# A transformer stack on eight cores: the last layer's five tiles get an order of calls of their own

## The chip, the cores and the metric

The kernel runs on the 8 cores of one Trainium2 chip, with the same program on each core. The cores do not talk to each other. The time is the device time of the slowest core in microseconds (us). Before the change the median of 3 runs is 628.17 us (628.15 to 628.49).

Each core has TensorE (PE) for products, VectorE (DVE), ScalarE (ACT) and GpSimd (POOL) for the element work, and SyncE (SP), which issues transfers. Each engine works through its own list of instructions in order; semaphores make one wait for another.

## The reference

The input is 4 sequences of 1024 tokens with 128 features, in float32. Cut to what matters:

```
x = layernorm(x + causal_attention(x))              # one head, 128 wide
y = x
for i in range(6):                                  # 6 layers
    q, k, v = split(shift(y) @ Wqkv[i])             # 16 heads of 64
    q = rotary(l2norm(q) * qs) ; k = rotary(l2norm(k) * ks)
    o = local_attention(q, k, v)                    # windows of 32, look back one window, factor 8
    y = o @ Wo[i] + y
    n = layernorm(shift(y)) * g + b
    a, gate = split(n @ W1[i] + b1[i])
    y = (a * gelu(gate)) @ W2[i] + b2[i] + y
x = layernorm(x + y)
```

`shift` moves half of the features by one token.

## The kernel before

**Tiles and stages.** Each core takes 640 tokens of one sequence, which are 5 tiles of 128 tokens (two cores share a sequence and overlap by 256 tokens, so no layer needs an exchange). With 6 layers there are 30 pairs of layer and tile, counted T = 0 to 29; T = 25 to 29 are the last layer. The first attention is a prologue of about 40 us. Then come the tiles. For each of them the helpers are:

- `fetch` splits the input in a high and a low part (ACT, then DVE); `project_k`, `project_q` and `values` multiply it by the weights in three products per half (PE lines 625 to 627). `square_k`, `square_q` (ACT 863, 868), `sum_k`, `sum_q` (DVE 1083, 1088), `floor_k`, `floor_q` and `norm_k`, `norm_q` (POOL 472, 477) make the inverse lengths.
- `rotate_*0` and `rotate_*1` (DVE 1051, 1055) multiply by the rotary tables, `add_k` and `add_q` (POOL 481, 485) add the parts, `scale_k` (DVE 1101) and `scale_q` (POOL 490) apply the lengths. `turn_k` and `turn_q` transpose on PE (604), `copy_k` and `copy_q` bring the result back (ACT 886, 846).
- `scores` (PE 661, 665), `top` (DVE 1106), `lower` (PE 676), `exps` (ACT 911), `total` and `inverse` (DVE 1117, 1122) make the softmax. `turn_p`, `copy_p`, `weigh` (PE 686), `share` (DVE 1128), `turn_o`, `copy_o`, `outputs` (PE 695) and `add_x` (DVE 1133) finish the attention. `copy_v` (ACT 892, DVE 1112) writes V, which SP moves into the block layout `vbd` with 16 transfers per tile (line 407).

**Feed-forward chunks.** It goes by chunks of two, two and one tiles; f = 15, 16 and 17 are those of the last layer. The chain is `shift` (DVE 1139), `mean` (PE 703), `centre`, `squares` (POOL 495), `variance`, `add_eps`, `deviation` (POOL 501), `diagonal`, `spread` (PE 716), `normed` (DVE 1165), `gain` (ACT 920), `low_part` (DVE 1170), `up` (PE 729 to 731, three groups), `gates` with Gelu (ACT 928), `hidden` (DVE 1175), `down` (PE 740) and `add_y` (DVE 1182). Exp and Gelu need different tables on ACT, so the trace shows table loads between `exps` and `gates`. After the last layer `last_turn`, `last_sum`, `last_deviation` and `last_normed` make the final layer norm.

**What sets the order.** Each engine had a loop `for s in STEPS`. Its body is a fixed list of calls, each with an offset: `at_tile(s - 18, scores, 0)` calls `scores(T, 0)` for T = s - 18, where that is a tile. `at_chunk` and `at_weights` do the same for chunks and for the pieces of the next layer's weights. So within one pass each engine runs one fixed sequence, and every tile meets the same sequence. The loops are unrolled when the program is built.

**What ties the tiles together.** Most buffers exist once or twice. PSUM has 8 banks: q uses 0 and 1, k uses 2 and 3, scores, `weigh` and the layer norm share 4 and 5, and the transposes and `values` take 6 and 7 in turn. `scores(T+1)` therefore waits until `share(T)` has read banks 4 and 5. The feed-forward uses banks 2, 3 and 0 for `up` and 2 for `down`. A tile of the next layer can be fetched once `add_y` of the chunk that holds its tokens is done: tiles 27 and 28 wait for `add_y(13)`, tile 29 waits for `add_y(14)`.

Of the kernel before, what the change touches and what calls it, by code (L numbers as in the profile page):

```python
# [56 lines left out]
def build(nc, t):  # L57
    ctx = ExitStack()
    with ctx:
# [318 lines left out]
        with nc.Block() as block:  # L378
# [50 lines left out]
            def _(pool):  # L429
# [95 lines left out]
            @block.tensor
            def _(pe):
# [258 lines left out]

            @block.scalar
            def _(act):
# [144 lines left out]
                for s in STEPS:  # L932
                    at_tile(s - 24, next_wo)
                    at_tile(s - 21, fetch_one_of, 4)
                    at_chunk(s - 22, next_ff)
# [27 lines left out]
                    at_tile(s - 20, fetch_one_of, 0)  # L963

            @block.vector
            def _(dve):
# [374 lines left out]
```

## Time and profile before

| | |
|---|---|
| median of 3 runs | 628.17 us |
| profiled execution | 628.61 us |
| its span, first to last instruction, slowest core (3) | 626.8 us |
| spans of all cores | 623.7 to 626.8 us |
| busy: PE, DVE, POOL, ACT | 567.3, 505.2, 467.0, 413.0 us |
| mean granted TensorE clock of the cores | 0.964 to 0.974 |

How to read it: a share of busy time is an average over the whole span, so the time line and the windows are needed to see the end by itself. Times in the rows are in us from the first instruction. A row of the time line gives start, duration, engine, line, operation, what is written from what, and a count where equal instructions follow each other; in brackets stands the idle time of that engine before it, and who ended it. Rows that follow each other on an engine overlap by some 0.1 us. The granted clock is 1.00 at 2.4 GHz and 0.50 at 1.2 GHz.

### The profile page before, as it was taken

The page shows a single profiled execution, that of the slowest core. Times are in us where ns is not written, and L with a number is a line of the kernel's source. Part 1 is how long each engine was busy: PE and PEld are TensorE (multiplying, and loading weights), DVE is VectorE, ACT ScalarE, POOL GpSimd, SP SyncE. Part 2 cuts the span into 40 slices and gives each one's busy share as a digit, 9 for nine tenths or more (in the row PEclk, how much of TensorE's full clock was granted, in tenths as well). Part 3 has the DMA queues.
Part 4 walks back from the last instruction along what each step waited for, and adds up shares of the span by engine and source line. Part 5 has one row for each costly group of instructions (what it writes and reads, how often), then busy time and mean ns, then how long its engine had stood idle before and what let it go on. Part 6 is the DMA issues. An engine that isn't in the chain of part 4 may idle for free.

```text
span 626.8 us, 17685 instructions; the slowest of 8 cores (623.7 to 626.8 us)
## 1 busy us (share of the span) xinstructions
PE 567.3 (91%) x6675; PEld 469.9 (75%) x6675; DVE 505.2 (81%) x872; ACT 413.0 (66%) x696; POOL 467.0 (75%) x234
## 2 busy tenths in 40 slices
PE   4955899999999999999999999999999999999774
PEld 2644688788788878888788888788787787887563
DVE  0758999899888798988898998897988898987334
ACT  3613676868778867778857688777778677776321
POOL 7447898877888877898877888877888876777001
PEclk9977999999999999999999999999999999999985
DMA  7320433254433344343363334243332223221200
GB/s 213 113 84 24 111 91 101 75 114 105 107 82 100 81 111 116 91 101 82 80 120 108 87 100 103 70 118 107 93 93 50 69 70 97 72 57 44 52 1 21
DMA packets 34590, 55.09 MB, mean 88 GB/s; under 512 B 9806, under 2 KB 14156, under 8 KB 34508
## 3 DMA queue, kind: packets, MB, share of 16 engines
q1 hardware_dynamic: 31258, 50.45, 31.8%
q10 hardware_dynamic: 3250, 3.52, 1.9%
q8 instruction: 55, 0.90, 0.6%
q14 instruction: 27, 0.22, 0.1%
HBM read 22.14 MB, written 0.33 MB: 36 GB/s over the span
## 4 chain that ended last, share of the span: by engine, by line
PE 44%; POOL 22%; DVE 16%; issue 13%; ACT 2%; DMA 1%; SPq 1%; DVEq 0%; POOLq 0%
PE ps L604 9%; POOL rn L477 7%; POOL rn L472 7%; PE ps L665 6%; POOL t L490 5%; PE ps L695 4%; DVE t L1055 3%; PE ps L686 3%; PE ps L625 3%; PE ps L740 3%; PE ps L627 2%; PE ps L626 2%; DVE t L1051 2%; PE ps L729 2%; DVE ss L1083 2%
## 5 line engine op out<-in xcount | busy, mean ns | idle before, releaser
L472 POOL TENSOR_TENSOR rn<-ss,half 128x16 f32<-128x16 f32 x30 | 87.3, 2910 | 19.4 <-DVE ss L1092 17.8
L477 POOL TENSOR_TENSOR rn<-ss,half 128x16 f32<-128x16 f32 x30 | 87.1, 2904 | 9.8 <-DVE ss L1096 9.8
L1051 DVE TENSOR_TENSOR t<-ps,rot 128x1024 f32<-128x1024 f32 x60 | 73.2, 1219 | 16.8 <-ACT sq L863 14.6
L485 POOL TENSOR_TENSOR t<-t 128x1024 f32<-128x1024 f32 x30 | 71.1, 2369 | 19.8 <-DVE t L1055 19.7
L481 POOL TENSOR_TENSOR t<-t 128x1024 f32<-128x1024 f32 x30 | 73.2, 2439 | 13.2 <-DVE t L1055 13.1
L1055 DVE TENSOR_TENSOR t<-ps,rot 128x512 f32<-128x512 f32 x120 | 76.6, 680 | 0.0
L604 PE MATMUL ps<-ident,t 128*128 128x128 f32 x480 | 64.2, 276 | 8.4 <-POOL t L490 7.9
L886 ACT COPY kpad<-ps 64x512 f32<-64x512 f32 x120 | 69.7, 581 | 3.0 <-PE ps L604 0.8
L604 PEld LDWEIGHTS ps<-ident,t 128*128 128x128 f32 x480 | 53.6, 141 | 20.3 <-POOL t L490 12.3
L665 PE MATMUL ps<-kpad,qT 128*32 128x128 f32 x1920 | 64.9, 276 | 0.0
L625 PE MATMUL ps<-wqk_lo,xs_hi 128*128 128x512 f32 x120 | 54.2, 451 | 11.2 <-DVE xs_lo L1032 11.2
L686 PEld LDWEIGHTS ps<-vbd,pT 128*32 128x32 f32 x1920 | 52.4, 112 | 13.6 <-issue 13.6
L686 PE MATMUL ps<-vbd,pT 128*32 128x128 f32 x1920 | 60.3, 279 | 2.5 <-DMA vbd<-vsb 1.4
L665 PEld LDWEIGHTS ps<-kpad,qT 128*32 128x32 f32 x1920 | 48.8, 109 | 16.3 <-issue 16.3
L490 POOL TENSOR_TENSOR t<-t,rn 128x1024 f32<-128x1024 f32 x30 | 57.1, 1904 | 4.6 <-POOL rn L477 0.4
L695 PEld LDWEIGHTS ps<-oT,wo 128*128 128x128 f32 x480 | 58.2, 192 | 1.6 <-issue 0.9
L695 PE MATMUL ps<-oT,wo 128*128 128x128 f32 x480 | 58.5, 275 | 0.7 <-ACT oT L846 0.7
L846 ACT COPY pT<-ps 128x512 f32<-128x512 f32 x60 | 32.3, 591 | 36.0 <-PE ps L604 35.8
L846 ACT COPY oT<-ps 128x512 f32<-128x512 f32 x60 | 32.2, 590 | 30.2 <-PE ps L604 30.2
L911 ACT ACTIVATE prob<-ps 128x512 f32<-128x512 f32 x60 | 35.9, 598 | 23.1 <-PE ps L676 22.8
L1106 DVE TENSOR_REDUCE nmax<-ps 128x8 fp32r<-128x512 f32 x60 | 41.2, 686 | 10.8 <-PE ps L665 9.8
L627 PE MATMUL ps<-wqk_hi,xs_hi 128*128 128x512 f32 x120 | 48.0, 400 | 0.0
(133 smaller groups left out, 1427.9 us busy)
## 6 DMA issues: line engine op xcount, KB each, us to landing
vbd<-vsb SPq DMA_DIRECT2D x480, 64.0 KB, 2.0
raw<-in_wqkv SPq DMA_DIRECT2D x18, 512.0 KB, 4.1
rot<-in_rot SPq DMA_DIRECT2D x6, 640.0 KB, 4.8
wo<-in_wo ACTq DMA_DIRECT2D x5, 512.0 KB, 4.1
raw<-in_w SPq DMA_DIRECT2D x6, 341.0 KB, 3.2
qk_sc<-in_qk_sc SPq DMA_DIRECT2D x6, 128.0 KB, 6.2
w<-in_w ACTq DMA_DIRECT2D x5, 128.0 KB
t<-in_xT SPq DMA_DIRECT2D x1, 512.0 KB, 4.2
```

The lines of the kernel that those rows point to most:

```text
L472: nc.gpsimd.tensor_tensor(rn[:, T % 2, 1, :], ss[:, T % 2, 1, :], half[:, :], ALU.pow).then_inc(k_norm, 1)
L477: nc.gpsimd.tensor_tensor(rn[:, T % 2, 0, :], ss[:, T % 2, 0, :], half[:, :], ALU.pow).then_inc(q_norm, 1)
L481: nc.gpsimd.tensor_tensor(t1[:, 1, :], t1[:, 1, :], t2[:, 1, :], ALU.add).then_inc(k_added, 1)
L485: nc.gpsimd.tensor_tensor(t1[:, 0, :], t1[:, 0, :], t2[:, 0, :], ALU.add).then_inc(q_added, 1)
L490: nc.gpsimd.tensor_tensor(by_head(t1[:, 0, :]), by_head(t1[:, 0, :]), per_head(rn[:, T % 2, 0, :]), ALU.mult).then_inc(q_ready, 1)
L604: mm = nc.tensor.transpose(ps[:, bank, m * P:(m + 1) * P], src[:, o:o + P], ident[:, :])
L625: nc.tensor.matmul(ps[:, bank, :], xs_hi[:, T % 2, :], lo, start=True, stop=False)
L665: mm = nc.tensor.matmul(ps[w * WIN:(w + 1) * WIN, 4 + j, (m % 4) * P:(m % 4 + 1) * P], qT[:, T % 2, m, w * WIN:(w + 1) * WIN], kpad[:, m, ...
L686: mm = nc.tensor.matmul(ps[w * WIN:(w + 1) * WIN, 4 + m // 4, (m % 4) * P:(m % 4 + 1) * P], pT[:, m, w * WIN:(w + 1) * WIN], vbd[:, T % 2, ...
L695: mm = nc.tensor.matmul(ps[:, 1, 0:P], wo[:, m, :], oT[:, m, :], start=(m == 0), stop=(m == PAIRS - 1))
L1051: nc.vector.tensor_tensor(by_head(t1[:, g, :]), src, cos, ALU.mult).then_inc(done, 1)
L1055: nc.vector.tensor_tensor(by_head(t2[:, g, :])[:, :, e:e + DH // 2], src[:, :, DH // 2 - e:DH - e], sin, ALU.mult).then_inc(done, 1)
```

## The change

No operation, buffer or semaphore changes. The loop over `STEPS` is cut on every engine. In front of it stands a written list of calls, then a shorter loop for the tiles between, then a second written list. `at_tile`, `at_chunk` and `at_weights` now pass only the tiles 3 to 24, the chunks 3 to 14 and the weights of layers 2 to 4. The core of the diff, with the lists of the end (those of the start are left out, as are those of ScalarE before tile 25):

```diff
-            if 0 <= T < ALL:
+            if 3 <= T < ALL - 5:
                 piece(T, *which)
...
-                for s in STEPS:
+                rest_of_first(); add_k(0); add_q(0); norm_k(0); norm_q(0)
...
+                for s in range(89, 102):
                     at_tile(s - 81, add_k)
...
+                add_k(21); add_q(21); norm_k(21); norm_q(21); scale_q(21)
+                split_weights(5, K_PIECE); add_k(22); add_q(22); norm_k(22); squares(11)
+                deviation(11); norm_q(22); scale_q(22); add_k(23); split_weights(5, Q_PIECE)
+                add_q(23); norm_k(23); squares(12); deviation(12); norm_q(23)
+                scale_q(23); add_k(24); split_weights(5, W1_PIECE); add_q(24); norm_k(24)
+                norm_q(24); scale_q(24); norm_k(25); split_weights(5, V_PIECE); add_q(25)
+                add_k(25); squares(13); deviation(13); norm_q(25); scale_q(25)
+                add_k(26); norm_k(26); add_q(26); norm_q(26); scale_q(26)
+                norm_k(27); add_k(27); squares(14); add_q(27); deviation(14)
+                norm_q(27); scale_q(27); norm_k(28); add_k(28); add_q(28)
+                squares(15); deviation(15); norm_q(28); scale_q(28); add_k(29)
+                norm_k(29); norm_q(29); add_q(29); scale_q(29); squares(16)
+                deviation(16); squares(17); deviation(17); last_deviation(15); last_deviation(16)
...
             @block.tensor
...
+                scores(25, 0); turn_o(24, 0); turn_o(24, 1); scores(25, 1); up(13, 2)
+                lower(25, 0); lower(25, 1); values(26, 0); values(26, 1); outputs(24)
+                turn_p(25, 0); turn_p(25, 1); down(13); turn_k(26, 0); weigh(25)
+                project_k(27); project_q(27, 0); turn_q(26, 0); turn_k(26, 1); project_q(27, 1)
+                turn_q(26, 1); scores(26, 0); turn_o(25, 0); scores(26, 1); turn_o(25, 1)
+                lower(26, 0); project_k(28); mean(14); values(27, 0); values(27, 1)
+                variance(14); lower(26, 1); outputs(25); turn_p(26, 0); turn_p(26, 1)
+                spread(14); project_q(28, 0); turn_k(27, 0); turn_k(27, 1); weigh(26)
+                project_q(28, 1); turn_q(27, 0); turn_q(27, 1); up(14, 0); up(14, 1)
+                turn_o(26, 0); scores(27, 0); scores(27, 1); turn_o(26, 1); up(14, 2)
+                lower(27, 0); lower(27, 1); outputs(26); down(14); values(28, 0)
+                values(28, 1); mean(15); project_k(29); variance(15); turn_p(27, 0)
+                turn_k(28, 0); project_q(29, 0); spread(15); turn_p(27, 1); turn_k(28, 1)
+                project_q(29, 1); weigh(27); turn_q(28, 0); turn_q(28, 1); scores(28, 0)
+                turn_o(27, 0); scores(28, 1); values(29, 0); turn_o(27, 1); lower(28, 0)
+                lower(28, 1); values(29, 1); up(15, 0); turn_p(28, 0); turn_p(28, 1)
+                outputs(27); turn_k(29, 0); weigh(28); turn_q(29, 0); turn_k(29, 1)
+                up(15, 1); scores(29, 0); turn_o(28, 0); turn_o(28, 1); up(15, 2)
+                lower(29, 0); turn_q(29, 1); outputs(28); scores(29, 1); mean(16)
+                down(15); lower(29, 1); variance(16); turn_p(29, 0); turn_p(29, 1)
+                spread(16); weigh(29); up(16, 0); turn_o(29, 0); turn_o(29, 1)
+                up(16, 1); outputs(29); up(16, 2); mean(17); last_turn(15)
+                variance(17); down(16); spread(17); up(17, 0); up(17, 1)
+                up(17, 2); down(17); last_turn(16); last_turn(17)
...
             @block.scalar
...
+                copy_q(28, 1); gain(15); copy_o(27, 0); copy_v(29, 0); copy_o(27, 1)
+                exps(28, 0); exps(28, 1); gates(15, 0); copy_p(28, 0); copy_p(28, 1)
+                copy_k(29, 0); copy_q(29, 0); copy_k(29, 1); gates(15, 1); copy_o(28, 0)
+                copy_o(28, 1); gates(15, 2); copy_q(29, 1); exps(29, 0); exps(29, 1)
+                copy_p(29, 0); copy_p(29, 1); gain(16); copy_o(29, 0); copy_o(29, 1)
+                gates(16, 0); gates(16, 1); gates(16, 2); gain(17); gates(17, 0)
...
             @block.vector
...
+                floor_k(26); rotate_q1(26); top(25, 0); top(25, 1); sum_q(26)
+                copy_v(26, 1); hidden(13, 0); hidden(13, 1); hidden(13, 2); scale_k(26)
+                floor_q(26); total(25); add_x(24); add_y(13); fetch_one_of(27, 2)
...
+                floor_k(29); rotate_k0(29); inverse(27); rotate_k1(29); share(27)
+                sum_q(29); rotate_q0(29); rotate_q1(29); top(28, 0); floor_q(29)
+                top(28, 1); low_part(15); scale_k(29); copy_v(29, 1); total(28)
+                inverse(28); share(28); top(29, 0); hidden(15, 0); hidden(15, 1)
+                add_x(27); add_x(28); shift(16); hidden(15, 2); centre(16)
+                top(29, 1); add_y(15); add_eps(16); diagonal(16); normed(16)
+                total(29); inverse(29); low_part(16); share(29); add_x(29)
+                shift(17); hidden(16, 0); centre(17); hidden(16, 1); hidden(16, 2)
+                add_eps(17); diagonal(17); normed(17); add_y(16); low_part(17)
```

The old order of PE at the same place, from the loop's body, was `turn_q(28)`, `up(15,0)`, `up(15,1)`, `scores(28,0)`, `turn_o(27)`, `scores(28,1)`, `up(15,2)`, `lower(28,0)`, `outputs(27)`, `down(15)`, `values(29)`, `lower(28,1)`, `turn_p(28)`, `turn_k(29)`, `weigh(28)`, `turn_q(29)`, `scores(29,0)`, `turn_o(28)`, `scores(29,1)`, `lower(29,0)`, `outputs(28)`, `mean(16)`, `lower(29,1)`, `variance(16)`, `turn_p(29)`, `spread(16)`, `weigh(29)`, `up(16,0)`, `up(16,1)`, `turn_o(29)`, `up(16,2)`, `outputs(29)`, `down(16)`, `last_turn(15)`, `mean(17)`.

## Rows read from the trace of the kernel before

**Rows 1.** The page, busy time of each engine, its share of the span, instructions

```profile
PE 567.3 (91%) x6675; PEld 469.9 (75%) x6675; DVE 505.2 (81%) x872; ACT 413.0 (66%) x696; POOL 467.0 (75%) x234
```

**Rows 2.** Windows: length, busy PE, PEld, DVE, ACT, POOL, clock, DMA share, GB/s

```profile
489.70:587.00 97.30, 92.69 (x1232) 77.74 (x1231) 81.17 (x134) 66.79 (x114) 67.89 (x32) 1.00 0.28 69
588.40:605.60 17.20, 13.04 (x127) 11.49 (x128) 6.55 (x15) 6.21 (x11) 1.31 (x2) 0.80 0.02 5
605.60:626.80 21.20, 9.29 (x41) 7.48 (x39) 8.27 (x36) 1.98 (x5) 3.07 (x5) 0.61 0.05 15
```

**Rows 3.** Time line of TensorE: `project_k(27)`, `scores(26,0)`, `scores(27,0)`

```profile
521.33 0.50 PE L625 MATMUL ps<-wqk_lo,xs_hi 128*128 128x512 f32 x1 [0.26 <-DVE xs_lo L1032]
...
529.44 0.39 PE L661 MATMUL ps<-maskw,identb 128*128 128x512 bf16 x1 [0.38 <-DVE on L1128]
...
547.15 0.39 PE L661 MATMUL ps<-maskw,identb 128*128 128x512 bf16 x1
```

**Rows 4.** Time line from `scores(28,0)` to `scores(29,0)`, TensorE and ScalarE

```profile
566.38 0.39 PE L661 MATMUL ps<-maskw,identb 128*128 128x512 bf16 x1
...
571.49 1.28 ACT L911 ACT_TABLE_LOAD   x1
572.78 0.60 ACT L911 ACTIVATE prob<-ps 128x512 f32<-128x512 f32 x1
...
575.43 0.38 PE L676 MATMUL ps<-nmax,identr 128*128 128x512 f32 x1
...
579.16 1.96 PE L686 MATMUL ps<-vbd,pT 128*32 128x128 f32 x64
...
582.52 0.39 PE L661 MATMUL ps<-maskw,identb 128*128 128x512 bf16 x1 [0.38 <-DVE on L1128]
```

**Rows 5.** Groups of VectorE by line, 484 to 587 us: count, busy, mean ns, idle

```profile
L1055 DVE TENSOR_TENSOR t<-ps,rot 128x512 f32<-128x512 f32 x20 | 12.8, 680 | 0.0
L1051 DVE TENSOR_TENSOR t<-ps,rot 128x1024 f32<-128x1024 f32 x10 | 12.2, 1220 | 2.2 <-ACT sq L863 2.1
L1106 DVE TENSOR_REDUCE nmax<-ps 128x8 fp32r<-128x512 f32 x12 | 8.3, 688 | 4.6 <-PE ps L665 4.4
```

**Rows 6.** Time line of the end, from `outputs(28)` to the products of chunk 17

```profile
586.42 1.95 PE L695 MATMUL ps<-oT,wo 128*128 128x128 f32 x16
...
595.57 3.64 PE L686 MATMUL ps<-vbd,pT 128*32 128x128 f32 x64 [0.72 <-DVE ysh L1165]
...
599.33 1.23 DVE L1128 TENSOR_TENSOR on<-ps,rden 128x1024 f32<-128x1024 f32 x1 [2.38 <-PE ps L686]
...
600.63 1.28 ACT L928 ACT_TABLE_LOAD   x1 [4.14 <-PE ps L731]
...
603.51 2.02 PE L695 MATMUL ps<-oT,wo 128*128 128x128 f32 x16 [0.66 <-ACT oT L846]
...
606.87 0.48 DVE L1182 SCALAR_TENSOR_TENSOR xT<-ps,vec,yT 128x256 f32<-128x256 f32 x1 [1.01 <-PE ps L740]
607.27 0.21 DVE L1139 COPY ysh<-yT 64x128 f32<-64x128 f32 x1
...
613.19 0.48 PE L729 MATMUL ps<-xn_hi,w_lo 128*128 128x128 f32 x1 [1.67 <-DVE xn_lo L1170]
...
616.52 0.35 PE L731 MATMUL ps<-xn_hi,w_hi 128*85 128x128 f32 x1
```

**Rows 7.** Time line of SP: the 16 moves of V of tile 28

```profile
557.08 10.75 SPq L407 DMA_DIRECT2D vbd<-vsb  x16
```

**Rows 8.** Windows of 2 us around the falls of the clock, columns as in rows 2

```profile
586.00:588.00 2.00, 2.00 (x24) 1.88 (x17) 0.69 (x1) 0.60 (x1) 0.00 (x0) 1.00 0.26 59
588.00:590.00 2.00, 0.97 (x7) 0.66 (x5) 0.87 (x3) 0.00 (x0) 0.00 (x0) 1.00 0.22 53
...
592.00:594.00 2.00, 1.20 (x9) 0.96 (x8) 1.74 (x4) 1.07 (x2) 0.70 (x1) 0.82 0.00 0
...
608.00:610.00 2.00, 0.66 (x4) 0.38 (x3) 0.44 (x2) 0.00 (x0) 0.61 (x2) 1.00 0.00 0
```

More of the change, by code:

```diff
@@ new lines, in _ @@
+                weigh(3); turn_q(4, 0); turn_q(4, 1); scores(4, 0); turn_o(3, 0)
+                turn_o(3, 1); scores(4, 1); lower(4, 0); outputs(3); values(5, 0)
+                values(5, 1); mean(1); lower(4, 1); project_k(6); variance(1)
+                turn_p(4, 0); turn_p(4, 1); project_q(6, 0); turn_k(5, 0); turn_k(5, 1)
+                spread(1); project_q(6, 1); weigh(4); turn_q(5, 0); turn_q(5, 1)
+                up(1, 0); up(1, 1); scores(5, 0); turn_o(4, 0); turn_o(4, 1)
+                scores(5, 1); up(1, 2); lower(5, 0); outputs(4); down(1)
@@ new lines, in _ @@
+                spread(2); project_q(8, 1); weigh(6); turn_q(7, 0); turn_q(7, 1)
+                up(2, 0); up(2, 1); scores(7, 0); turn_o(6, 0); turn_o(6, 1)
+                scores(7, 1); up(2, 2); lower(7, 0); outputs(6); down(2)
+                values(8, 0); values(8, 1); mean(3); lower(7, 1); project_k(9)
+                variance(3); turn_p(7, 0); turn_p(7, 1); project_q(9, 0); turn_k(8, 0)
+                turn_k(8, 1); spread(3); project_q(9, 1); weigh(7); turn_q(8, 0)
+                turn_q(8, 1); up(3, 0); up(3, 1)
@@ new lines, in _ @@
+                turn_q(24, 1); scores(24, 0); turn_o(23, 0); turn_o(23, 1); scores(24, 1)
+                lower(24, 0); outputs(23); project_k(26); mean(13); lower(24, 1)
+                values(25, 0); values(25, 1); variance(13); turn_p(24, 0); project_q(26, 0)
+                turn_p(24, 1); turn_k(25, 0); spread(13); turn_k(25, 1); project_q(26, 1)
+                weigh(24); turn_q(25, 0); turn_q(25, 1); up(13, 0); up(13, 1)
+                scores(25, 0); turn_o(24, 0); turn_o(24, 1); scores(25, 1); up(13, 2)
@@ new lines, in _ @@
+                sum_k(5); top(4, 1); floor_k(5); sum_q(5); add_x(3)
+                floor_q(5); shift(1); fetch_one_of(6, 1); centre(1); copy_v(5, 1)
+                scale_k(5); add_eps(1); total(4); diagonal(1); next_rot(9)
+                inverse(4); normed(1); rotate_k0(6); rotate_k1(6); low_part(1)
+                share(4); rotate_q0(6); rotate_q1(6); top(5, 0); sum_k(6)
+                top(5, 1); hidden(1, 0); hidden(1, 1); floor_k(6); hidden(1, 2)
+                sum_q(6); add_x(4); add_y(1); fetch_one_of(7, 2); floor_q(6)
@@ new lines, in _ @@
+                hidden(2, 0); hidden(2, 1); floor_k(8); hidden(2, 2); sum_q(8)
+                add_x(6); add_y(2); floor_q(8); shift(3); fetch_one_of(9, 4)
+                centre(3); copy_v(8, 1); scale_k(8); add_eps(3); total(7)
+                diagonal(3); inverse(7); normed(3); rotate_k0(9); rotate_k1(9)
+                low_part(3); share(7); rotate_q0(9); rotate_q1(9); top(8, 0)
+                sum_k(9); top(8, 1); hidden(3, 0); hidden(3, 1); floor_k(9)
+                hidden(3, 2); sum_q(9); add_x(7)
```

197 lines of the change are left out of this document (178 added, 19 removed).

## The prediction

> **What bounds the kernel now.** I read first the busy shares, then the busy time by stretch, then the time line of the last 140 us engine by engine, and last the granted clock at the end. TensorE is busy 91% of the span, VectorE 81% [rows 1]. From 489.70 to 587.00 us, where tiles 25 to 29 still follow each other, TensorE is busy 92.69 of 97.30 us at full clock [rows 2]: since no operation is removed, an order that keeps TensorE fed can gain at most the idle 4.61 us there, plus work that it carries into a later gap. After 588.40 the picture is another: TensorE is busy 13.04 of 17.20 and 9.29 of 21.20 us, at a mean clock of 0.80 and 0.61 [rows 2]. There each engine waits for the one before it, and the end is set by a chain of single operations.
>
> **Where the change begins.** I wrote the old loop out as its sequence of calls and compared it with the new lists, engine by engine. The new lists for the first three tiles are the old sequence, call for call; so are the loops between. The first call in another place is a weight rounding on ScalarE, `round_weights(5, K_PIECE)`, one tile later and still four tiles ahead of its use; then come `add_k(23)` on GpSimd, `floor_q(24)` on VectorE and `project_q(25,0)` on TensorE, at about 485 us. What comes before costs nothing either way. SP's list is untouched; its moves of V start when both halves of V are copied, so they shift with `copy_v`. The profiled execution took 628.61 us around its span of 626.8; the median of the runs is 628.17, and I take the sum off that.
>
> **Tiles 25 to 27.** I lay the new lists out by hand with the traced durations, each call starting when its engine is free and its last input is there. The order spreads things thinner at first. `down(13)` stands behind `turn_p(25,1)`, and `add_y(13)` behind `scale_k(26)`, `total(25)` and `add_x(24)`; so I get `add_y(13)` at 523.7 to 524.1, and behind it `fetch(27)`, 0.6 us on ScalarE and 0.6 on VectorE; `project_k(27)` starts at 525.4 instead of 521.33 [rows 3]. It was the next work of TensorE; now `turn_k(26,0)` and `weigh(25)` (0.5 + 1.9 us) stand ahead of it and only 0.5 us stays empty. `scores(26,0)` comes at 530.05 instead of 529.44 [rows 3]: a loss of 0.6. For `scores(27,0)` I get 548.4 instead of 547.15 [rows 3], 0.5 of it only because `turn_o(26,0)` now goes ahead of it.
>
> **Tile 28.** `up(15,0)` and `up(15,1)` stood between `turn_q(28,1)` and `scores(28,0)` and go behind it. But `scores(28,0)` also needs `share(27)`, which I get at 564.75 to 566.0, so it starts at 566.05 against 566.38 [rows 4]: a gain of 0.3, and TensorE is empty for 0.9 us.
>
> **From scores(28,0) to scores(29,0).** These 16.14 us (566.38 to 582.52) [rows 4] are the largest change. Before, `outputs(27)`, `down(15)` and both `values(29)` stood ahead of `lower(28,1)` (575.43) [rows 4]. Now VectorE does `sum_q(29)` and `rotate_q0(29)` (1.2 each), `rotate_q1(29)` (two of 0.68), then both maxima (0.69 each) [rows 5]; the second ends at 571.25. `lower(28,1)` ends at 571.7, `exps(28,1)` (0.60) at 572.6. ScalarE then has a table load of 1.28 [rows 4] and `gates(15,0)` of about half a us ahead of `copy_p(28)`, which ends at 575.45. TensorE meanwhile does `up(15,0)`, `turn_p(28)` to 574.3, `outputs(27)` (1.79) to 576.1, `turn_k(29,0)` (0.55), `weigh(28)` (1.9) to 578.5, `turn_q(29,0)`, `turn_k(29,1)` and `up(15,1)` (0.54 + 0.50 + 0.72) to 580.3. `share(28)` (1.23) is done at 579.85. GpSimd's `scale_q(29)` ends at 577.8, since both norms now come ahead of `add_q(29)`; it is not last. So `scores(29,0)` starts at 580.3 against 582.52: **-2.2 us**. The bounds of this term: if TensorE never waited, the 4.61 us of [rows 2] would go, and 2.4 us of work more, since `up(15,2)`, `down(15)` and `turn_q(29,1)` now stand behind `scores(29,0)`: a gain of 7.0; if nothing is recovered from tile 27 it stays 1.25 late. I take the middle one, because the waits that I can name (share, the table load) are in the rows.
>
> One price in this stretch is disputed. Before, the load at 571.49 has no idle time ahead of it, and `exps(28,0)` starts at 572.78: a switch costs 1.29 us [rows 4]. The Trainium skill (ScalarE: Activation LUTs, What ACT_TABLE_LOAD costs) puts a switch to another set at 2.66 us, since a drain of 1.38 us comes on top of the load. By it the two switches of this stretch (before `gates(15,0)` and before `exps(29,0)`) would add some 2.0 us, an estimate. The trace does not agree with that here; it decides, and the rule is a rival below.
>
> **From scores(29,0) to weigh(29).** To the end of `outputs(28)` both orders have 5.85 us of TensorE work (582.52 to 588.37) [rows 4, 6]. Then `scores(29,1)`, `mean(16)` and `down(15)` come ahead of `lower(29,1)`, while the chain of chunk 16 (shift, mean, centre, squares, deviation, spread) runs beside it; I get 7.2 us to `weigh(29)`, as before (588.37 to 595.57). No gain and no loss.
>
> **weigh(29) itself.** It took 3.64 us at half clock; `weigh(28)` took 1.96 at full clock [rows 4, 6]. The clock fell after a stretch in which TensorE was busy 0.97 of 2 us from 588 on and 1.20 of 2 from 592 on, where the fall lies [rows 8]. In the new order scores, mean, `down(15)`, lower, variance, the turns and spread fill about 5.8 of those 7.2 us, which is nearer to the rows at full clock (2.00 of 2 us from 586 on) [rows 8] than to those. I take full clock: **-1.7 us**; the bounds are 0 and -1.7.
>
> **From share(29) to shift(17).** Before: 599.33 to 607.27, 7.94 us [rows 6]. In it `up(16,0)` and `up(16,1)` delay `turn_o(29,0)` by 0.5; the table load at 600.63 and `gates(16,0)` delay `copy_o(29)` by 0.2 to 0.6; `shift(17)` stands behind `add_y(16)`, which itself waited 1.01 us for `down(16)` [rows 6], so it comes 1.4 us after the end of `add_x(29)`. In the new order the two `turn_o` go ahead of `up(16,1)`, the two `copy_o` ahead of the gates, `add_x(29)` and `shift(17)` ahead of all of chunk 16. What is left: share 1.23, turns 1.1, the second copy 0.6, outputs 2.02 [rows 6], `add_x` 0.29 and some 0.3 of gaps: 5.5 us. **-2.4 us.** `down(16)` now stands ahead of `spread(17)` and delays it by some 0.25: **+0.25**. From `normed(17)` on both lists are the same.
>
> **Sum.** -2.2 - 1.7 - 2.4 + 0.25 = -6.05 us; 628.17 - 6.05 = **622.1 us**.
>
> **Rivals.**
> *The clock stays half for weigh(29)* on the core that ends last: 623.8. For it: every core shows a fall at that place. Against it: the added work. Chance 0.20.
> *The last feed-forward chunk too runs at full clock.* TensorE was busy 0.66 of 2 us from 608 on [rows 8], and the mean clock of the last 21 us is 0.61 [rows 2]; `down(16)` now lies in that gap. The 18 products of chunk 17 took 3.68 us at half clock (613.19 to the end of the last at 616.87) [rows 6]; at full clock they would take half of it: -1.8, 620.3. Chance 0.12.
> *TensorE is fed nearly without gaps* and the first term is -7.0: 617.3. Chance 0.05.
> *Nothing is recovered:* tiles 28 and 29 stay 1.25 late and `weigh(29)` stays slow; only the last stretch gains: 628.17 + 1.25 - 2.15 = 627.3, no difference. For it: TensorE was 95% busy before, and my own layout loses in tiles 25 to 27. Chance 0.13.
> *A switch of ScalarE's tables costs more than its row.* If the engine stood for one more load length (1.29) at each of the two switches, `copy_p(28)` would wait all of it and `exps(29,0)` the 0.7 beyond its margin of 0.6: 2.0 us, 624.1. The Trainium skill's figure above would do the same. Against it: the row at 571.49 and the one behind it. Chance 0.02.
> *Slower, by way of the next layer's input.* VectorE must pass `copy_v(26,1)`, three `hidden(13)`, `scale_k(26)`, `total(25)` and `add_x(24)` before `add_y(13)`. I let only 1.1 us of waiting be felt among them. VectorE's waits for TensorE's results in the rows of the end are 1.01 and 2.38 us [rows 6]; six waits of 1.5 one after another make 9, so 7.9 more, and nothing behind `project_k(27)` on TensorE goes on: 628.17 - 6.05 + 7.9 = 630.0. It turns the sign once `project_k(27)` starts after about 531.5. The same head-of-line wait could come from `copy_v(29,0)`, now ahead of `exps(28)` on ScalarE: it needs tile 28's move of V, whose issue alone took 10.75 us [rows 7], so about 569 to 570.5 in the new order, just when the copy is due. Chance 0.10.
>
> **How the numbers follow.** The forecast of 622.1 (620.9 to 623.3) has 0.38. Below 626.9, faster by more than the 0.2% that can be told from no change here, lie all cases but the last two kinds: 0.38 + 0.20 + 0.12 + 0.05 + 0.02 = 0.77. Within 0.2%: 0.13. Slower by over 0.2%: 0.10. The range from 618.5 to 627.5 leaves out the slower rival and most of the gap-free one.
>
> **What would show it.** `project_k(27)` later than 521.33 by about 4 us with TensorE still fed; `scores(29,0)` near 580; `weigh(29)` at about 1.96 us; `copy_o(29)` ahead of the last table load; `shift(17)` right behind `add_x(29)`. It is wrong if the body (up to `scores(29,0)`) moves by more than 2 us from what I give, or if TensorE's clock falls before `weigh(29)`.

## The result and the profile after

The changed kernel takes 622.41 us (median of 4 runs, 622.03 to 623.52) where the kernel before takes 628.16 (628.14 to 628.49): ratio 0.991, 95% interval 0.9893 to 0.9927. The forecast was 622.1, its own range 620.9 to 623.3. The total is right. Four of the steps behind it are not, and the start, which it put at nothing, moved too; these misses cancel, as the rows show. Some executions, of the kernel before too, had one die at a lower clock and took 7 to 13% longer; every number here leaves them out.

The page after: span, and busy time of each engine (answers to [rows 1]; the profiled execution took 622.78 us).

```profile
span 621.0 us, 17685 instructions; the slowest of 8 cores (617.1 to 621.0 us)
PE 568.1 (91%) x6675; PEld 468.6 (75%) x6675; DVE 506.8 (82%) x872; ACT 413.5 (67%) x696; POOL 467.4 (75%) x234
```

The work is the same; TensorE is as busy as before. The three stretches of [rows 2] in the kernel after, core 0, with the end of the last one moved to the new span (length, busy PE, PEld, DVE, ACT, POOL, clock, DMA share, GB/s):

```profile
489.70:587.00 97.30, 93.09 (x1202) 76.49 (x1200) 81.28 (x131) 65.60 (x113) 70.85 (x34) 1.00 0.29 71
588.40:605.60 17.20, 14.53 (x173) 12.14 (x172) 9.19 (x22) 7.32 (x13) 1.87 (x4) 1.00 0.01 2
605.60:621.00 15.40, 6.30 (x34) 5.11 (x33) 7.12 (x31) 1.98 (x5) 2.52 (x4) 0.64 0.08 21
```

In the first stretch hardly anything changes (92.69 us busy before). In the second TensorE has 14.53 us of work instead of 13.04, and the clock is 1.00 instead of 0.80. The third is 15.40 us long instead of 21.20. So on this core the gain shows behind 588 us; what the body gained is hidden there by a late start.

The time line after, core 0, answers to [rows 3], [rows 4] and [rows 6]: `project_k(27)`, `scores(26,0)`, `scores(27,0)`, `scores(28,0)`, `scores(29,0)`; `outputs(28)`, the load and `exps(29,0)`; `weigh(29)`, `share(29)`, the last load, `outputs(29)`, `add_x(29)`, `shift(17)`, `down(16)`, `spread(17)` and the first product of chunk 17.

```profile
528.24 0.50 PE L646 MATMUL ps<-wqk_lo,xs_hi 128*128 128x512 f32 x1
...
532.45 0.38 PE L682 MATMUL ps<-maskw,identb 128*128 128x512 bf16 x1
...
551.02 0.38 PE L682 MATMUL ps<-maskw,identb 128*128 128x512 bf16 x1
...
569.79 0.38 PE L682 MATMUL ps<-maskw,identb 128*128 128x512 bf16 x1 [0.85 <-issue]
...
582.93 0.39 PE L682 MATMUL ps<-maskw,identb 128*128 128x512 bf16 x1
...
586.55 1.95 PE L716 MATMUL ps<-oT,wo 128*128 128x128 f32 x16
587.41 1.28 ACT L1000 ACT_TABLE_LOAD   x1
588.70 0.60 ACT L1000 ACTIVATE prob<-ps 128x512 f32<-128x512 f32 x1
...
595.21 1.95 PE L707 MATMUL ps<-vbd,pT 128*32 128x128 f32 x64 [0.72 <-DVE ysh L1346]
...
597.28 1.23 DVE L1309 TENSOR_TENSOR on<-ps,rden 128x1024 f32<-128x1024 f32 x1 [0.63 <-issue]
...
600.40 1.28 ACT L1017 ACT_TABLE_LOAD   x1
600.52 2.02 PE L716 MATMUL ps<-oT,wo 128*128 128x128 f32 x16 [0.16 <-ACT oT L935]
602.59 0.29 DVE L1314 TENSOR_TENSOR yT<-ps,xT 128x128 f32<-128x128 f32 x1 [4.08 <-PE ps L716]
602.91 0.22 DVE L1320 COPY ysh<-yT 64x128 f32<-64x128 f32 x1
605.14 1.53 PE L761 MATMUL ps<-gl,w 128*128 128x256 f32 x6
606.51 0.38 PE L737 MATMUL ps<-sqc,ones 128*128 128x128 f32 x2
608.56 0.33 PE L750 MATMUL ps<-xn_hi,w_lo 128*128 128x128 f32 x1 [1.67 <-DVE xn_lo L1351]
```

Core 0, which ends last after, is late long before the new order begins: its first `weigh` starts at 78.06 us where core 3 of the kernel before has 76.58. Its `project_k(25)` starts at 486.67 against 485.36. Counted from there, in us, as the steps of the prediction go (before is core 3; core 3 of the kernel after agrees with core 0 within 0.15 us in every part but the start):

| part | before | after | difference | forecast |
|---|---|---|---|---|
| start to `project_k(25)` | 485.36 | 486.67 | +1.31 | 0 |
| to `scores(29,0)` | 97.16 | 96.26 | -0.90 | -2.2 |
| to the end of `outputs(28)` | 5.85 | 5.57 | -0.28 | 0 |
| to `weigh(29)` | 7.20 | 6.71 | -0.49 | 0 |
| to `share(29)` | 3.76 | 2.07 | -1.69 | -1.7 |
| to `shift(17)` | 7.94 | 5.63 | -2.31 | -2.4 |
| to the first product of chunk 17 | 5.92 | 5.65 | -0.27 | +0.25 |
| to VectorE's last row | 11.26 | 10.09 | -1.17 | 0 |
| sum | | | -5.80 | -6.05 |

One loss does not show in these two cores, because it lies ahead of `project_k(25)` in part. `top(22,0)` to `top(24,0)` takes 37.9 us on all eight cores before and 38.5 to 38.8 after. In that stretch ScalarE issues the three transfers of `next_ff(11)`, weights of the next layer, at another place: between `copy_p(22,1)` and `square_k(24)`, and no longer ahead of `copy_v(23,0)`. The last of the three and `square_k(24)`, kernel after, core 0:

```profile
469.95 0.47 ACTq L318 DMA_DIRECT2D vec<-in_vec  x1
470.52 1.03 ACT L952 ACTIVATE sq<-ps 128x1024 f32<-128x1024 f32 x1 [0.79 <-issue]
```

Before, `square_k(24)` has no idle time ahead of it. No run moves these transfers alone, so that they cause the 0.7 us is not shown.

The clock around the places where it fell before [rows 8], kernel after, core 0 (columns as there):

```profile
590.00:592.00 2.00, 2.00 (x12) 1.60 (x10) 1.33 (x3) 0.00 (x0) 0.61 (x1) 1.00 0.00 0
592.00:594.00 2.00, 1.51 (x13) 1.28 (x13) 0.76 (x3) 1.07 (x2) 0.70 (x1) 1.00 0.00 0
...
606.00:608.00 2.00, 0.90 (x6) 0.57 (x4) 0.97 (x3) 0.70 (x2) 0.00 (x0) 1.00 0.00 0
```

From 590 to 592 us TensorE now has no empty time, and the clock holds. `weigh(29)` runs at full clock on all eight cores (1.95 us); before, five of eight had it wholly or mostly at half clock.

### The profile page after: what moved, and what is told of

Same layout as the page of the kernel before. It is cut to its first block, busy times and chain, and to the rows that moved or that the text cites. A ratio compares the mean times of both kernels' runs of the same rounds, so it can differ in the third digit from the quotient of the medians.

```text
span 621.0 us, 17685 instructions; the slowest of 8 cores (617.1 to 621.0 us)
## 1 busy us (share of the span) xinstructions
PE 568.1 (91%) x6675; PEld 468.6 (75%) x6675; DVE 506.8 (82%) x872; ACT 413.5 (67%) x696; POOL 467.4 (75%) x234
## 4 chain that ended last, share of the span: by engine, by line
PE 45%; POOL 24%; DVE 15%; issue 11%; ACT 3%; DMA 1%; SPq 0%; DVEq 0%; POOLq 0%; ACTq 0%
PE ps L625 10%; POOL rn L476 7%; POOL rn L471 7%; PE ps L686 6%; POOL t L489 5%; PE ps L716 4%; PE ps L646 3%; PE ps L761 3%; DVE t L1236 3%; PE ps L707 3%; PE ps L648 3%; PE ps L647 3%; DVE t L1232 2%; DVE ss L1264 2%; PE ps L750 2%
## 5 line engine op out<-in xcount | busy, mean ns | idle before, releaser
L476 POOL TENSOR_TENSOR rn<-ss,half 128x16 f32<-128x16 f32 x30 | 87.1, 2904 | 13.7 <-DVE ss L1277 13.7
L625 PE MATMUL ps<-ident,t 128*128 128x128 f32 x480 | 66.1, 278 | 6.9 <-POOL t L489 5.9
L707 PE MATMUL ps<-vbd,pT 128*32 128x128 f32 x1920 | 58.6, 274 | 1.8 <-DVE ysh L1346 1.7
L707 PEld LDWEIGHTS ps<-vbd,pT 128*32 128x32 f32 x1920 | 50.9, 110 | 12.1 <-issue 10.7
```

The lines of the kernel that those rows point to most:

```text
L476: nc.gpsimd.tensor_tensor(rn[:, T % 2, 0, :], ss[:, T % 2, 0, :], half[:, :], ALU.pow).then_inc(q_norm, 1)
L625: mm = nc.tensor.transpose(ps[:, bank, m * P:(m + 1) * P], src[:, o:o + P], ident[:, :])
L707: mm = nc.tensor.matmul(ps[w * WIN:(w + 1) * WIN, 4 + m // 4, (m % 4) * P:(m % 4 + 1) * P], pT[:, m, w * WIN:(w + 1) * WIN], vbd[:, T % 2, ...
```

## The experiments

Three theories, each with a rival, came out of this. **Terms:** the tail and the body each bring what their rows say. **Standing copies:** the body gained less than laid out because VectorE and GpSimd hold each other up. **Clock:** it hangs on how TensorE is fed, and decides `weigh(29)`, the last chunk and also which core is last. Differences below are to the kernel before that ran beside (628.26 to 628.45 us).

**1. Tail alone.** Old order up to `weigh(29)`, new behind it.

```diff
-                weigh(29); up(16, 0); up(16, 1); turn_o(29, 0); turn_o(29, 1); up(16, 2)
+                weigh(29); up(16, 0); turn_o(29, 0); turn_o(29, 1); up(16, 1)
...
-                gates(16, 0); copy_o(29, 0); copy_o(29, 1)
+                copy_o(29, 0); copy_o(29, 1); gates(16, 0)
```

> The old order up to weigh(29), the new order only behind it (turn_o ahead of up(16,1), copy_o ahead of the gates, add_x(29) and shift(17) ahead of chunk 16, down(16) behind variance(17)). Theory of terms: the prediction's third term stands by itself. On core 3 share(29) to shift(17) went from 7.94 to 5.63 us with the whole change, so -2.3; weigh(29) stays at half clock on the core that ends last (3.6 us). If the last chunk then still runs at half clock the time is 628.2 - 2.3 = 625.9; if it runs at full clock, about 1.2 less, 624.7. Rival (the tail gains only because TensorE's clock is up when it comes to it, which the earlier order brings): under 1 us, 627.2 to 628.

Measured: 623.99 us (623.80 to 624.98), ratio 0.9936 (0.9922 to 0.995). `share(29)` to `shift(17)` is 5.63 us, as with the whole change; chunk 17 to the end 9.59 and 10.03 us on cores 3 and 0 (11.26 before). `weigh(29)` is still 3.48 and 2.94 us there. The rival falls: the tail needs nothing from the earlier order, and by itself brings back the last chunk's clock in part, as the whole change does.

**2. Body alone.** New order up to `weigh(29)`, old behind it (the diff above the other way round).

> The new order up to weigh(29), the old order behind it. Theory of terms, by differences read on core 3: up to scores(29,0) -0.9, to the end of outputs(28) -0.3, to weigh(29) -0.5, weigh(29) itself -1.7 at full clock: -3.4, so 624.8; the last stretch as before (share(29) to shift(17) 7.9 us, or 7.5 where the clock is up), the last chunk at half clock. Rival (the gains overlap, since an earlier weigh(29) only waits for the same chunk 16): 627 or more.

Measured: 625.45 us (624.67 to 625.99), ratio 0.9955 (0.9941 to 0.9968). `weigh(29)` takes 1.95 us, `share(29)` to `shift(17)` 7.51, chunk 17 to the end 11.26 on cores 0 and 3. The rival falls and the terms show in the rows; the time gained 2.8 us of the 3.4. Runs 1 and 2 together gain 7.1, more than the 5.8 of the whole change: in the profiled runs the core that ends last starts `project_k(25)` at 485.44 and 485.08 us, not at 486.67. That `weigh(29)` ran at full clock and the last chunk did not says that the two falls of the clock are separate matters.

**3. Old order up to tile 27.** New only from `scores(28,0)` on.

> The old order up to tile 27, the new order only from scores(28,0) on (on VectorE from sum_k(29), on ScalarE from gain(15), on GpSimd from add_k(29)). Theory: the new order of tiles 25 to 27 loses time: scores(28,0) came 2.1 us later, counted from project_k(25), while the stretch from scores(28,0) to scores(29,0) gained 3.0. On VectorE shift(13) took 2.17 us for its first copy beside add_k(25) on GpSimd (0.29 before), squares(13) 1.60 beside scale_k(25) (0.61 before), shift(14) 1.36 (0.21 before). With the old order there, the loss goes: 622.4 - 2.1 = 620.3 or a little less (up(15,0) and up(15,1) no longer stand ahead of scores(28,0)); the three operations are back at 0.29, 0.61 and 0.21. Rival (TensorE's work is the same sum, and what tiles 25 to 27 give up is only what tile 28 gets back): 622.4, no difference from the whole change.

Measured: 619.55 us (619.12 to 620.27), ratio 0.986 (0.9843 to 0.9876): faster than the whole change by 2.9. `top(24,0)` to `top(25,0)` is 17.37 us again (19.84 with the whole change), and `shift(13)` takes 0.28 us for a copy. The rival falls: what tiles 25 to 27 lose does not come back at tile 28.

**4. The prologue filled.** The first 40 us are the same in both kernels, yet there core 0 of the kernel after lost its time. Ten microseconds of the prologue, cores 0 and 7 (columns as in [rows 2]):

```profile
core 0 of [0, 1, 2, 3, 4, 5, 6, 7], span 621.0 us
...
40.00:50.00 10.00, 7.98 (x25) 6.27 (x25) 2.41 (x6) 2.86 (x5) 1.06 (x3) 0.50 0.18 66
...
core 7 of [0, 1, 2, 3, 4, 5, 6, 7], span 617.1 us
...
40.00:50.00 10.00, 6.17 (x26) 4.37 (x25) 4.77 (x9) 5.48 (x10) 1.77 (x3) 0.91 0.27 61
```

The same products run at half clock on core 0, and at full clock for most of the time on core 7.

```diff
+                def keep_busy(bank, n):
+                    for _ in range(n):
+                        nc.tensor.matmul(ps[:, bank, :], identb[:, :], maskw[:, 0:512], start=True, stop=True)
...
                     turn_x(1)
+                    keep_busy(3, 17)
                     first_values(TILES - 1)
                     for qt in range(2, TILES):
+                        keep_busy(3, (2, 2, 6)[qt - 2])
                         turn_x(qt)
...
-                values(0, 1); project_k(1)
+                values(0, 1); keep_busy(5, 24); project_k(1)
```

> The whole change, and in the prologue's idle stretches of TensorE 51 products more (bf16, 128x512, into banks that nobody reads then): 17 ahead of the last values of the first attention, 10 among the last transposes, 24 ahead of project_k(1). In the profiled run of the changed kernel core 0 ended last, at 621.0 where the middle core has 618.6 (die 0) and 617.9 (die 1); its weigh(0) was already at 78.06, the others at 74.7 to 76.2, and its clock from 40 to 50 us was 0.50 where core 7 had 0.91. Theory: the clock in the prologue, not the changed order, decides which core is last and costs the time some 2.5 us. With the fill all cores keep full clock to the first projections, weigh(0) comes within 1 us on all cores, at 74.5 or earlier, and the time is 622.4 - 2.5 = 619.9. Rival (the cores differ in when their inputs arrive): the spread stays, 622.4 or more.

Measured: 619.89 us (619.76 to 620.87), ratio 0.9871 (0.9856 to 0.9886). The same stretch, core 0:

```profile
40.00:50.00 10.00, 9.81 (x45) 5.80 (x45) 5.44 (x11) 5.48 (x10) 2.61 (x4) 1.00 0.16 55
```

The clock is 1.00 there on all eight cores. `weigh(0)` starts at 72.68 to 74.48 us (74.74 to 78.06 without the fill), so the late core is gone. The theory named only a part: the median core too starts `weigh(0)` 1.9 us earlier (73.75 against 75.65). The spread of 1.8 is more than the 1.0 expected. It is there before the first product that was added; TensorE's first twelve products in this run, cores 6 and 2:

```profile
6.37 6.26 PE L597 MATMUL ps<-t,gl 128*128 128x512 f32 x12 [6.37 <-DMA ident<-in_ident]
7.03 7.68 PE L597 MATMUL ps<-t,gl 128*128 128x512 f32 x12 [7.03 <-DMA ident<-in_ident]
```

The inputs came 0.66 us apart, so the rival has that part. The products themselves took 1.42 us longer on core 2: their weight loads fall to the 0.19 us of full clock at 9.47 us on core 6 and at 13.26 on core 2.

**5. Old order, `weigh(29)` filled.** 11 such products in the idle stretches ahead of it, nothing moved.

```diff
-                outputs(28); mean(16); lower(29, 1); variance(16); turn_p(29, 0); turn_p(29, 1); spread(16)
+                outputs(28); keep_busy(3, 4); mean(16); lower(29, 1); keep_busy(3, 4); variance(16)
+                turn_p(29, 0); turn_p(29, 1); keep_busy(3, 3); spread(16)
```

> The old order throughout, and 11 products more (bf16, 128x512, into bank 3, which nobody reads then) in TensorE's idle stretches ahead of weigh(29): 4 behind outputs(28), 4 behind lower(29,1), 3 behind turn_p(29,1). Nothing else moves. Theory (the clock at weigh(29) hangs on TensorE being fed in the 7 us before, whatever feeds it): weigh(29) takes 1.96 us on every core, where before five cores of eight had 3.2 to 3.6 and core 3, which ended last, 3.64; the time is 628.2 - 1.7 = 626.5. The last chunk keeps half clock, since nothing changes there (its first product to the end 11.3 us). Rival (the clock comes back because scores(29,1), mean(16) and down(15) in the new order make another kind of work, or because weigh(29) comes earlier): still 3.6 us on some cores, 628.2.

Measured: 626.26 us (625.43 to 627.20), ratio 0.9963 (0.995 to 0.9977). `weigh(29)` on core 7, which ends last:

```profile
596.55 1.96 PE L711 MATMUL ps<-vbd,pT 128*32 128x128 f32 x64 [0.72 <-DVE ysh L1351]
```

It is so on all eight cores, and from the end of `outputs(28)` to `weigh(29)` it is 6.7 us on each, as in the new order. Idle work does for the clock what the reordered work does. Chunk 17 keeps 11.26.

**6. The two copies on ScalarE.** The stretch that cost the body its gain, VectorE and GpSimd, first the kernel before: `norm_k(25)`, the first copy of `shift(13)`, `squares(13)`, `scale_k(25)`.

```profile
498.37 2.91 POOL L472 TENSOR_TENSOR rn<-ss,half 128x16 f32<-128x16 f32 x1
499.75 0.29 DVE L1139 COPY ysh<-yT 64x256 f32<-64x256 f32 x1
501.76 0.61 POOL L495 TENSOR_TENSOR sqc<-xc 128x256 f32<-128x256 f32 x1 [0.49 <-DVE xc L1146]
502.20 1.26 DVE L1101 TENSOR_TENSOR t<-t,rn 128x1024 f32<-128x1024 f32 x1
```

And the kernel after, core 0: `add_k(25)`, the two copies, `scale_k(25)`, `squares(13)`.

```profile
500.80 2.38 POOL L480 TENSOR_TENSOR t<-t 128x1024 f32<-128x1024 f32 x1
501.14 2.19 DVE L1320 COPY ysh<-yT 64x256 f32<-64x256 f32 x1
503.36 0.29 DVE L1321 COPY ysh<-yT 64x256 f32<-64x256 f32 x1
504.86 1.22 DVE L1282 TENSOR_TENSOR t<-t,rn 128x1024 f32<-128x1024 f32 x1
504.95 1.60 POOL L494 TENSOR_TENSOR sqc<-xc 128x256 f32<-128x256 f32 x1 [1.76 <-DVE xc L1327]
```

The copy that began 0.34 us into `add_k` ended 0.15 after it; `squares`, begun 0.09 into `scale_k`, ended 0.47 after that. The one that comes second stands until the first is done. `shift(14)` (1.35 us beside `add_k(27)`) and a copy of `fetch(28)` (0.70 beside `scale_q(26)`) do the same. On all eight cores of the kernel before no copy of `shift` and no subtraction of `fetch` takes over 0.29 us, and no `squares` over 0.62. One operation did stand there too: `low_part(14)`, beside `scale_q`, took 1.09 us (`low_part(17)`, of the same size and alone, 0.29).

```diff
             @block.vector
...
-                add_x(23); shift(13); centre(13)
+                add_x(23); centre(13)
             @block.scalar
...
-                exps(24, 0); square_k(26)
+                exps(24, 0); shift(13); square_k(26)
```

> The whole change, with shift(13) and shift(14) moved from VectorE to ScalarE, which is idle at both places (behind exps(24,0) and behind copy_o(25,0)). Theory: the loss of tiles 25 to 27 is VectorE's copy standing still while GpSimd runs add_k (2.17 and 1.36 us against 0.29 and 0.21 before), and then squares(13) standing beside scale_k(25) (1.60 against 0.61). With the copies on ScalarE they take about 0.4 us each although add_k runs; top(24,0) to top(25,0) falls from 19.83 to 18.4 or less (17.37 in the old order), top(26,0) to top(27,0) from 17.80 to about 17.0; the body is 2.2 us shorter and the time 620.2. If squares(13) still meets scale_k(25), 1.0 of it stays: 621.2. Rival (it is project_k(26) ahead of mean(13) and the late down(13) that cost the time, the long copies only fill a wait): both stretches stay within 0.4 us, 622.4.

Measured: 620.08 us (619.42 to 620.21), ratio 0.9866 (0.9853 to 0.988). Time line of core 3 (`add_k(25)`, the copies on ScalarE, `scale_k(25)`, `squares(13)`):

```profile
499.99 2.40 POOL L480 TENSOR_TENSOR t<-t 128x1024 f32<-128x1024 f32 x1
500.34 0.41 ACT L1016 COPY ysh<-yT 64x256 f32<-64x256 f32 x1 [1.44 <-DVE yT L1321]
500.77 0.40 ACT L1017 COPY ysh<-yT 64x256 f32<-64x256 f32 x1
502.42 1.23 DVE L1289 TENSOR_TENSOR t<-t,rn 128x1024 f32<-128x1024 f32 x1
502.49 1.63 POOL L494 TENSOR_TENSOR sqc<-xc 128x256 f32<-128x256 f32 x1
```

ScalarE's copies are not held up by `add_k`. `top(24,0)` to `top(25,0)` falls to 18.2 us, `top(26,0)` to `top(27,0)` from 17.8 to 16.6, and `top(24,0)` to `top(29,0)` from 87.1 to 83.8; before it was 88.2. `squares(13)` still stands beside `scale_k(25)`.

**7. The last chunk filled.** 2, 6 and 3 products behind `last_turn(15)`, `spread(17)` and `up(17,2)`.

```diff
-                variance(17); down(16); spread(17); up(17, 0); up(17, 1); up(17, 2); down(17)
+                keep_busy(1, 2); variance(17); down(16); spread(17); keep_busy(1, 6)
+                up(17, 0); up(17, 1); up(17, 2); keep_busy(1, 3); down(17)
```

> The whole change, and 11 products more in TensorE's idle stretches around the last chunk: 2 behind last_turn(15), 6 behind spread(17), 3 behind up(17,2). Theory: in the profiled run of the changed kernel the clock of the last chunk fell on cores 0, 3 and 6 (its products start 309 to 345 ns each) and not on the other five (273); with the fill it stays up on all eight, the first product of chunk 17 to the last row of VectorE takes 9.3 to 9.6 us on every core (10.1 to 10.2 on cores 0 and 3 now, 11.3 before the change). The core that ends last gains 0.7: 621.7. Rival (the fall has another cause than the empty 1.7 us ahead of up(17,0)): the same three to five cores at half clock, 622.4.

Measured: 621.63 us (620.76 to 622.09), ratio 0.9891 (0.9878 to 0.9905). The products of `up` in chunk 17 on core 6, least, middle and greatest duration in ns, without the fill and then with it:

```profile
L752 PE MATMUL ps<-xn_hi,w_hi x6: 273/345/420, 606.8 to 609.2; 128*128 128x128 f32 x4, 128*85 128x128 f32 x2
```

```profile
L756 PE MATMUL ps<-xn_hi,w_hi x6: 238/274/276, 606.6 to 608.1; 128*128 128x128 f32 x4, 128*85 128x128 f32 x2
```

With the fill chunk 17 to the end takes 8.9 us on every core. Its size in the time, 0.8, lies within the spread of either kernel's runs; the trace is what shows it.

**8. All together.** Old order up to tile 27, new from 28, both fills.

> The old order up to tile 27 and the new one from scores(28,0) on, with the prologue's 51 products and the last chunk's 11. Theory (the three effects lie in different stretches and add): 622.4 - 2.9 (measured for the order) - 2.5 (measured for the prologue) - 0.7 (last chunk) = 616.3. Rival (the prologue's gain is lost again where the next bound is VectorE, or the last core is then another one): 618 or more.

Measured: 615.48 us (615.28 to 615.71), ratio 0.9795 (0.9782 to 0.9809), a little more than the sum.

**9. New order throughout, copies on ScalarE, both fills.**

> The whole new order with shift(13) and shift(14) on ScalarE, the prologue's 51 products and the last chunk's 11. Theory: without the two standing copies the new order of tiles 25 to 27 is no worse than the old one, it is a little better: top(24,0) to top(29,0) took 83.8 us with the copies on ScalarE, 84.7 with the old order up to tile 27, 87.1 with the whole change. So 615.5 (all together, with the old order up to tile 27) - 0.9 = 614.6. Rival (the old order of tiles 25 to 27 is better by itself): 616 or more.

Measured: 615.57 us (615.20 to 615.93), ratio 0.9798 (0.9783 to 0.9812). No difference from run 8: the expected 0.9 did not show in the time, though the rival's 616 did not come either. The traces of all eight cores say where it went. `top(24,0)` to `top(29,0)` takes 83.6 to 84.0 us (84.7 in run 8), so the 0.9 is there; but `top(22,0)` to `top(24,0)` takes 38.5 to 38.9 (37.9 in run 8). The new order of tiles 25 to 27 gains on the old one only what it lost just ahead of it.

**10. `squares(13)` freed.** As run 9, with `scale_k(25)` put off on VectorE.

```diff
-                floor_q(25); scale_k(25); add_eps(13); copy_v(25, 1); total(24); diagonal(13); inverse(24); sum_k(26)
+                floor_q(25); sum_k(26); add_eps(13); copy_v(25, 1); diagonal(13); scale_k(25); total(24); inverse(24)
```

> As the run before, and on VectorE sum_k(26), add_eps(13), copy_v(25,1) and diagonal(13) ahead of scale_k(25). Theory: squares(13) on GpSimd stood 1.63 us instead of 0.61 because scale_k(25), with both inputs in SBUF, began 0.07 us ahead of it; beside sum_k(26), with one input, it takes 0.61, the variance of chunk 13 comes 1.0 earlier, and top(24,0) to top(25,0) falls from 18.2 to about 17.3: 614.6 - 0.9 = 613.7. Rival (scale_k(25) is now late itself and turn_k(25) waits for it): squares(13) at 0.61, but the stretch still 18.2 and 614.6.

Measured: 617.95 us (617.27 to 619.29), ratio 0.9838 (0.9822 to 0.9854): 2.4 slower than run 9. `squares(13)`, `turn_k(25,0)`, `add_k(26)` and `low_part(13)` on the core that ends last:

```profile
500.12 0.61 POOL L494 TENSOR_TENSOR sqc<-xc 128x256 f32<-128x256 f32 x1
...
504.17 0.66 PE L631 MATMUL ps<-ident,t 128*128 128x128 f32 x4 [1.00 <-DVE t L1296]
...
508.41 2.35 POOL L480 TENSOR_TENSOR t<-t 128x1024 f32<-128x1024 f32 x1 [0.98 <-DVE t L1250]
508.48 2.56 DVE L1365 TENSOR_TENSOR xn_lo<-xn,xn_hi 128x256 fp32r<-128x256 f32 x1
```

The mechanism was right (0.61), the gain was not: `turn_k(25,0)` now waits 1.00 for `scale_k(25)`, as the rival said, and `low_part(13)`, 0.42 us in run 9, runs into `add_k(26)` and stands 2.56. `top(24,0)` to `top(25,0)` became 20.35.

**11. Gates first.** The whole change with `gates(16,0)` ahead of `copy_o(29,0)` again.

> The whole change with one call put back on ScalarE: gates(16,0) ahead of copy_o(29,0), as in the old order. Theory (the three swaps of the tail each have their own price): up(16,0) ends 1.0 us after weigh(29) begins to be shared out, then the table load of 1.28 and the gates of 0.45 stand ahead of copy_o(29,0), which comes 0.55 later; share(29) to shift(17) goes from 5.63 to 6.2 us and the time from 622.4 to 623.0. Rival (the table load is hidden behind share and the two turn_o anyway): 5.63, 622.4.

Measured: ratio 0.9937 (0.992 to 0.9953), 623.8 to 624.7 us in the runs compared. `share(29)` to `shift(17)` is 6.13 to 6.14 us on all eight cores: the swap is worth 0.50. That the time rose by more than that I can't allot: `weigh(0)` of the core that ended last was at 78.56, and four cores had chunk 17 partly at half clock.

**12. `shift(17)` behind chunk 16.** The whole change, with `add_y(16)` ahead of `shift(17)` and `down(16)` ahead of `mean(17)` again.

```diff
-                outputs(29); up(16, 2); mean(17); last_turn(15); variance(17); down(16); spread(17)
+                outputs(29); up(16, 2); down(16); mean(17); last_turn(15); variance(17); spread(17)
```

> The whole change with the other swap put back: shift(17) behind hidden(16,0..2) and add_y(16) on VectorE, and for it down(16) ahead of mean(17) on TensorE, as in the old order; copy_o and turn_o stay ahead of the gates and of up(16,1). Theory: the swaps are not additive. With copy_o ahead of the gates, chunk 16 comes later than in the old order (gates(16,2) ends at about 601.4 on core 3, down(16) at 603.4, add_y(16) at 603.9), so shift(17) behind it starts about 8.9 us after share(29), later than the old order's 7.94: +3.3, and the last chunk is back at half clock or not: 625.7 to 626.9. Rival (additive): the 1.4 us that the prediction priced for this part come back, share(29) to shift(17) 7.0 us, 623.8.

Measured: 628.08 us (626.60 to 628.63), ratio 0.9993 (0.9984 to 1.0003): the whole gain is gone. `share(29)`, `down(16)`, `add_y(16)` and `shift(17)` on the core that ends last:

```profile
596.90 1.23 DVE L1309 TENSOR_TENSOR on<-ps,rden 128x1024 f32<-128x1024 f32 x1 [0.63 <-issue]
...
604.06 1.54 PE L761 MATMUL ps<-gl,w 128*128 128x256 f32 x6 [1.18 <-DVE gl L1356]
605.63 0.48 DVE L1363 SCALAR_TENSOR_TENSOR xT<-ps,vec,yT 128x256 f32<-128x256 f32 x1 [1.68 <-PE ps L761]
606.03 0.21 DVE L1320 COPY ysh<-yT 64x128 f32<-64x128 f32 x1
```

`share(29)` to `shift(17)` is 9.13 us, more than before the change, and chunk 17 is at half clock on every core (11.26 to the end). The tail's swaps are not additive: putting chunk 16 off pays only where `shift(17)` does not stand behind it.

## Why the prediction was right or wrong

**Body, forecast -2.2, measured -0.90.** This step failed, in three terms. It laid each call out with its traced duration, as if an operation cost the same beside any other; four operations then stood beside GpSimd or VectorE work that they had not met before, and run 6 puts the two copies of `shift` at 3.3 us of the body. So `project_k(27)` came 5.6 us later than before (counted from `project_k(25)`), not 4.1, and `scores(28,0)` 2.1 later, not 0.3 earlier. In the other direction the layout was too careful: `scores(28,0)` to `scores(29,0)` took 13.14 us, not 14.25; `top(24,0)` to `top(29,0)` became 1.1 us shorter, and 4.5 without the copies' wait. Third, "what comes before costs nothing either way": `top(22,0)` to `top(24,0)` costs 0.7 on the median core, a part of it ahead of `project_k(25)`.

**`scores(29,0)` to `weigh(29)`, forecast 0, measured -0.77.** The fall of the clock was priced in `weigh(29)` alone. Before, `spread(16)` too was slow (1.22 us against 0.71); with the clock up, as in run 5 with the old order, the way from `outputs(28)` to `weigh(29)` is 0.5 shorter. The other 0.28 lies ahead of the end of `outputs(28)`, where the clock was full before too: the order's own gain.

**`weigh(29)`, forecast -1.7, measured -1.69.** Right, and for the reason given: run 5 gets the same from filling alone. The rival of half clock falls.

**`share(29)` to `shift(17)`, forecast -2.4, measured -2.31.** The sum held (5.63 against 5.5) and run 1 shows it alone. The split into parts did not: 1.4 us for the swap of `add_y(16)` and `shift(17)` is 3.5 in the new order (run 12).

**`spread(17)`, forecast +0.25, measured -0.27.** `down(16)` does come first, but `spread(17)` takes 0.38 us at full clock where it took 0.80. The step missed the clock again.

**Last chunk, forecast 0, measured -1.17.** The rival of full clock (-1.8, chance 0.12) came true for the 18 products on five of eight cores (2.01 us instead of 3.68), and in part on the others. It was sized too small: where the clock held to the last product (cores 1 and 5), the chunk took 8.88 us, 2.4 less than before. Runs 1 and 12 tie it to the tail's order, run 7 to the empty time around chunk 17.

**Start, forecast 0, measured +1.31.** Not in the prediction at all: the slowest of eight cores is one whose clock fell in the prologue (0.50 from 40 to 50 us; 0.81 on core 3 before), and which core that is differs from execution to execution. This and the body's miss (together 2.6) cancel against the three steps above that brought more than forecast (0.77, 0.52 and 1.17, together 2.5). The total of 622.1 was luck by that much.

The other rivals: the load at 587.41 ends as `exps(29,0)` begins at 588.70, 1.29 us after the load began, so the table switch costs its row again, as it does for all 272 loads of the eight cores. The 2.66 us of the Trainium skill (ScalarE: Activation LUTs, What ACT_TABLE_LOAD costs) do not show here. `project_k(27)` at 528.24 stayed ahead of the 531.5 from which the wait for the next layer's input would have turned the sign, and `copy_v(29,0)` began 0.1 us after `values(29,0)` ended, with no wait for the move of V.

## What to carry to other kernels

An order moved by hand is priced call by call, but a duration in a trace belongs to its neighbours too: before moving a copy or an operation with two inputs in SBUF, look at what the other engine will be doing then. Where a clock is granted by how TensorE is fed, price every operation in the stretch at the new clock, and try a few idle products before a reorder: here 62 of them and half of the new order gave 615.5 us, 6.9 less than the reorder alone. (On the old order such products were tried for `weigh(29)` only, run 5.) With eight cores the slowest one counts, and chance decides which it is, so compare all cores part by part, counted from a point behind the start and ahead of the first call that moved.

## What the hardware showed that was not expected

VectorE and GpSimd hold each other up by whole operations: 2.19 us for a copy of 0.29, 1.60 for a `squares` of 0.61, 2.56 for a `low_part` of 0.42. The Trainium skill (SBUF — State Buffer, Who interferes with whom) states it: the two share a pair of ports, taken by whichever starts first for its whole instruction, and a VectorE copy in a two-port mode or an operation with two SBUF inputs needs it. These rows agree, and the reductions and PSUM-fed operations beside them were not held up. Others do not, and there the measurement decides. `norm_k` and `norm_q` (2.91 us on GpSimd, 16 elements a partition) held up neither copies nor operations with two SBUF inputs: in the kernel before, on all eight cores, 256 copies of `shift` and 304 subtractions of `fetch` began inside one of the two and took at most 0.29 us, as alone. `add_k`, `scale_q` and `scale_k` held the other engine up. Why the two kinds differ stays open.

Products whose result nobody reads kept the clock at 1.00 where TensorE was empty: in the prologue on all eight cores, where without them it was 0.50 to 0.91 from 40 to 50 us. In runs 5 and 7 they cost nothing that the rows show: the parts without a change of clock kept their lengths.
